# A state-space layer with a mixture of experts: the in-chunk product on two 64-column tiles, and a new order of ScalarE's and VectorE's steps

## The chip, the cores and the metric

The kernel runs on one core of one Trainium2 chip. The metric is the device time of one execution in microseconds; the time of a kernel is the median over its runs. A trace of one profiled execution shows when each engine's instructions ran. The engines are TensorE (PE, with its weight loads listed apart as PEld), VectorE (DVE), ScalarE (ACT), GpSimd (POOL) and SyncE (SP), and each takes its own instructions in program order.

## The reference

The input is 2 sequences of 2048 tokens with 256 channels. After a layer norm, a state-space block (64 heads of 64, state size 128) and a mixture of experts are added to it. The change lies in the state-space block. Cut to what matters:

```python
z, xBC, dt = split(xn @ W_in)
xBC = silu(sum(xp[:, k:k+L] * conv_w[k] for k in range(4)) + conv_b)   # causal convolution, 4 taps
x, Bt, Ct = split(xBC)
dt = clip(softplus(dt + dt_bias)); A = -exp(A_log); xdt = x * dt
Lmat = where(tril, exp(A_cs[l] - A_cs[s]), 0)
Y_diag = einsum('bcln,bcsn,bhcls,bcshp->bclhp', C, B, Lmat, xdt)      # within a chunk
Y_off  = C @ state_in * exp(A_cs)                                      # from the running state
y = (Y_diag + Y_off + x * D) * silu(z)
out = rmsnorm(y) * norm_weight @ W_out
```

## The kernel before

Stages A to D (about the first 500 us) make the norm, the expert part and what all heads share. Stage E, the function `scan` (line 1073), does the state-space block for one sequence after the other. It takes the 64 heads in 8 groups of 8 and each sequence in 16 chunks of 128 tokens. One **step** n is one chunk of one group; a loop of 4 turns (TURNS) holds 32 written-out steps, two groups, so a sequence has 128 steps and the kernel 256, of which half have an even n. Every engine has a function `step` with its own order of the same steps, and they meet by semaphores (`need`). Stages are shifted against each other: within step n TensorE works on the product of chunk n, the decays of n+2 and n+3, and the projection of x for n+5.

The pieces that the change and the prediction speak of:

- **TensorE, `step` (line 1595)**: `turn_x` (transposes x, L1542), `from_state` (psYo, L1550), `in_chunk` (psYd, L1558), in even steps `decay(n+2, 1)`, then `state` (psSO, L1566), `turn_y` (transposes y, L1573), `proj_z` (L1520), in even steps `decay(n+3, 0)`, then `proj_x` (L1509), `out_high` (L1587), one more `decay` (L1532) and `out_low` (L1592).
- **The decay loop**: `psSeg` is a single PSUM bank. TensorE's `decay` writes the exponents of 4 heads there, ScalarE's `decay` (L1299) takes the exponential in place, VectorE's `weigh` (L1403) multiplies with CB into `dec` in SBUF and raises `m_ok`. TensorE's next `decay` waits for that `m_ok`. Two such rounds make a chunk, so four a pair of steps.
- **`in_chunk`**: for each of 8 heads, the weighted decays (128 x 128, loaded as weights) times `xdt` (128 x 64), float32. The trace has 4096 such matmuls for 2048 products: a float32 product is two passes.
- **VectorE, `step` (line 1455)**: `tap_k` for taps 1 to 3 of chunk n+4's convolution (L1389, two halves each), `weigh`, `x_dt` (L1396), `y_state` (L1414), `y_sum` (L1420, adds the in-chunk product), `state` (L1431), `y_low` (L1438) and last `add_out` (L1444), which waits for TensorE's `out_low` of the same step.
- **ScalarE, `step` (line 1320)**: `first_tap` (L1283), `decay`, `x_tok` (copies the transposed x out of the bank psT, L1305), `silu_z` (L1295), `silu_x` (L1290), `squares` (L1318) and `y_high` (L1311). Between exponentials and silus it loads another table. TensorE's `turn_y` waits for `x_tok`, as both transposes use psT, and `proj_z(n+2)` for `silu_z(n+1)`.

What TensorE's decay waits for:

```python
need(pe, m_ok, 2 * at(G, n) + j)
```

Of the kernel before, what the change touches and what calls it, by code (L numbers as in the profile page):

```python
# [29 lines left out]
P = 128  # L30
# [14 lines left out]
SG = 2  # L45
# [1027 lines left out]
def scan(nc, sem, v, sq):  # L1073
# [59 lines left out]
    with nc.Block() as block:  # L1133
# [109 lines left out]
        @block.scalar  # L1243
        def _(act):
            for c in act_sems:
                act.sem_inc(c, CREDIT)
            act.sem_inc(wh_ok, 4 + KT)

            def load_z(g):

                need(act, wl_ok, 4 * g)
                act.dma_start(wst_k, W_in[:, bass.ds(g * GC, GC)].rearrange("(k p) n -> p k n", p=P)).then_inc(w_in, 16)

            def high_z(g, w, k):

                if k == 0:
                    act.wait_ge(w_in, 16 * (3 * g + 1))
                nc.scalar.copy(wz[w][hi][:, k, :], wst_k[:, k, :]).then_inc(wh_ok, 1)

            def high_out(g, w, i):  # L1260

                if i == 0:
                    act.wait_ge(w_in, 16 * (3 * g + 2))
                for t in range(2 * i, 2 * i + 2):
                    c0 = 4 * GW + t * 6 + KC + 1
                    ins = nc.scalar.activation(wo[w][hi][:, t, :], wst[:, t * HID:(t + 1) * HID], ACT.Copy, scale=gr[w][:, c0:c0 + 1])
                ins.then_inc(wh_ok, 1)

            def high_x(G, n, u):

                g = group(G, n) + 1
                act.wait_ge(w_in, 16 * (3 * g + 3))
                need(act, x_mm, TU * at(G, n + 5))
                c = slice(u * TU * P, (u + 1) * TU * P)
                nc.scalar.copy(wx[hi][:, :, c], wst_k[:, :, c]).then_inc(wh_ok, 1)

            def first_tap(G, q, j):
                if j == 0:
                    if q % NC == 0:
                        constants_in(act, G, q)  # L1280
                    need(act, x_ok, at(G, q) - 1)
                need(act, x_mm, TU * at(G, q) + j + 1)
                nc.scalar.activation(cacc[q % 2][:, j, :], x_bank(G, q, j)[:, 0:SEG], ACT.Identity,  # L1283
                                     scale=const(q, j, 0), bias=const(q, j, KC)).then_inc(tap0, 1)

            def silu_x(G, q):
                m = q // 2
                need(act, conv, TU * at(G, q) + TU)
                need(act, xt_mm, at(G, SG * m) - 2)
                nc.scalar.activation(xs[m % 2][:, TU * (q % 2):TU * (q % 2) + TU, :], cacc[q % 2][:, :, :], ACT.Silu).then_inc(x_ok, 1)  # L1290

            def silu_z(G, n):
                need(act, z_mm, at(G, n) + 1)
                need(act, yf_ok, at(G, n) - 2)
                nc.scalar.activation(zs[(n // SG) % 2][:, n % SG, :], psZ[:, :], ACT.Silu).then_inc(z_ok, 1)  # L1295

            def decay(G, n, j):
                need(act, seg_mm, 2 * at(G, n) + j + 1)
                nc.scalar.activation(psSeg[:, :, :], psSeg[:, :, :], ACT.Exp).then_inc(exp_ok, 1)  # L1299

            def x_tok(G, n):

                need(act, xt_mm, at(G, n) + 1)
                need(act, v2_ok, at(G, n) - 1)
                nc.scalar.copy(flat(xt[n % 2]), psT[:, :]).then_inc(xt_ok, 1)  # L1305

            def y_high(G, n):

                need(act, yt_mm, at(G, n) + 1)
                need(act, op_mm, at(G, n))  # L1310
                nc.scalar.copy(flat(yT[hi]), psT[:, :]).then_inc(yth_ok, 1)  # L1311

            def squares(G, n):

                need(act, yf_ok, at(G, n) + 1)
                need(act, sq_ok, at(G, n))
                col = at(G, n) + (sq * (NG + 1) + 1) * NC - 1
                nc.scalar.activation(junk[:, :], flat(y[(n + 1) % 2]), ACT.Square, accum_out=ssq[:, bass.ds(col, 1)]).then_inc(sq_ok, 1)  # L1318

            def step(G, n):  # L1320
                for u in range(2):
                    if chunk(n) == 10 + u:
                        high_x(G, n, u)
                if n % 2 == 0:
                    first_tap(G, n + 4, 0)
                    decay(G, n + 2, 0)
                    first_tap(G, n + 4, 1)
                    x_tok(G, n + 1)
                    squares(G, n)
                    decay(G, n + 2, 1)  # L1330
                    y_high(G, n)
                    decay(G, n + 3, 0)
                else:
                    decay(G, n + 2, 1)
                    first_tap(G, n + 4, 0)
                    first_tap(G, n + 4, 1)
                    silu_z(G, n + 1)
                    x_tok(G, n + 1)
                    silu_x(G, n + 3)
                    squares(G, n)  # L1340
                    silu_x(G, n + 4)
                    y_high(G, n)
                    silu_z(G, n + 2)
                if chunk(n) == 0:
                    load_z(group(G, n) + 1)
                for i in range(2):
                    if chunk(n) == 2 + i:
                        high_z(group(G, n) + 1, 1 - gpar(n), i)
                    if chunk(n) == 6 + i:
                        constants_in(act, G, n + NC)  # L1350
                        high_out(group(G, n) + 1, 1 - gpar(n), i)

            constants_in(act, 0, 0)
            for q in range(0, 4, 2):
                for u in (q, q + 1):
                    for j in range(TU):
                        first_tap(0, u, j)
                silu_x(0, q)
                silu_x(0, q + 1)
            silu_z(0, 0)  # L1360
            x_tok(0, 0)
            silu_z(0, 1)
            if sq:
                act.wait_ge(o_out, OUT_DONE * sq)
            for n in range(SG):
                for j in range(2):
                    decay(0, n, j)
            with act.Fori(0, TURNS) as G:
                for n in range(STEPS):
                    step(G, n)  # L1370
            squares(TURNS, 0)
            y_high(TURNS, 0)

        @block.vector
        def _(dve):
# [16 lines left out]
            def x_dt(G, n):  # L1392
                need(dve, xt_ok, at(G, n) + 1)
                need(dve, yd_mm, at(G, n) - 1)
                need(dve, xdec_ok, at(G, n) - 1)
                nc.vector.tensor_tensor(xdt[n % 2][:, :, :], xt[n % 2][:, :, :], per_head(n, 0), ALU.mult).then_inc(xdt_ok, 1)  # L1396

            def weigh(G, n, j):

                need(dve, exp_ok, 2 * at(G, n) + j + 1)  # L1400
                need(dve, yd_mm, at(G, n) - 3)
                d = dec[(n // SG) % 2][:, n % SG, HH * j:HH * j + HH, :]
                nc.vector.tensor_tensor(d, psSeg[:, :, :], CBT[:, chunk(n), :].unsqueeze(1).to_broadcast([P, HH, P]), ALU.mult).then_inc(m_ok, 1)  # L1403
# [51 lines left out]
            def step(G, n):  # L1455
                even = n % 2 == 0
                tap_k(G, n + 4, 1)
                if even:
                    weigh(G, n + 2, 0)
                else:  # L1460
                    weigh(G, n + 2, 1)
                tap_k(G, n + 4, 2)
                tap_k(G, n + 4, 3)
                x_dt(G, n + 1)
                y_state(G, n)
                y_sum(G, n)
                if even:
                    weigh(G, n + 2, 1)
                state(G, n)
                if even:  # L1470
                    weigh(G, n + 3, 0)
                y_low(G, n)
                for i in range(2):
                    if chunk(n) == 7 + i:
                        low_out(group(G, n) + 1, 1 - gpar(n), i)
                add_out(G, n)
# [17 lines left out]
        def _(pe):  # L1494
# [57 lines left out]
            def in_chunk(G, n):  # L1552
                need(pe, xdt_ok, at(G, n) + 1)
                need(pe, v_ok, at(G, n))
                for h in range(GH):
                    if h % HH == 0:
                        need(pe, m_ok, 2 * at(G, n) + h // HH + 1)
                    mm = nc.tensor.matmul(psYd[:, h, :], dec[(n // SG) % 2][:, n % SG, h, :], xdt[n % 2][:, h, :], start=True, stop=True)  # L1558
                mm.then_inc(yd_mm, 1)

            def state(G, n):
# [91 lines left out]
```

## Time and profile before

| | |
|---|---|
| median of 3 runs | 2985.57 us (2980.98 to 2985.9) |
| the profiled execution's own time | 2984.75 us |
| its span, first to last instruction | 2982.7 us |
| busy: PE, PEld | 2599.7 us (87%), 2179.2 us (73%) |
| busy: DVE, ACT, POOL | 2235.0 us (75%), 1767.1 us (59%), 1750.8 us (59%) |
| PE busy between 1000 and 1600 us | 584.04 of 600 us |

A busy PE is not a PE at its peak: matmuls are pipelined, the profile models their ends, and a matmul counts as busy for longer than it keeps the next one back. What a group of matmuls costs is therefore read from the start of its first to the start of the next group. In a steady stretch of stage E an odd step and an even step alternate, and the same times come back to within some hundredths of a microsecond in every turn.

### The profile page before, as it was taken

What the parts mean: (1) busy time and instruction counts of PE and PEld (TensorE: products, weight loads), DVE (VectorE), ACT (ScalarE), POOL (GpSimd) and SP (SyncE); (2) the same over time, 40 slices, a digit from 0 to 9 for tenths busy, and PEclk for the clock granted to TensorE, in tenths of its full rate; (3) what the DMA queues carried; (4) which work ended last, traced back from release to release, by engine and by line L of the source; (5) the groups of instructions that cost most, each with busy time, mean ns of one, the idle gap of its engine ahead of it and who ended that gap; (6) DMA issues with size and microseconds to landing.
All of it is one profiled execution on the core that took longest, in us unless ns stands there. A gap on an engine that the chain in (4) does not pass through costs nothing. (4 is left out here: it accounts for less than half of the span.)

```text
span 2982.7 us, 56939 instructions
## 1 busy us (share of the span) xinstructions
PE 2599.7 (87%) x17932; PEld 2179.2 (73%) x17933; DVE 2235.0 (75%) x4151; ACT 1767.1 (59%) x3188; POOL 1750.8 (59%) x1484
## 2 busy tenths in 40 slices
PE   4408655999999999999999769999999999999997
PEld 3407544888788878887888658888888788888886
DVE  7797424878787878787878758787878787878786
ACT  2301214666666666666666556666666676766664
POOL 3291773666566656665666536665666566666664
PEclk9756787999999999999999979999999999999999
DMA  5500686000000000000000130000000000000001
GB/s 186 195 7 36 158 178 165 18 14 17 15 17 14 17 15 17 14 17 15 17 14 17 46 121 18 15 17 15 17 15 17 15 17 14 18 15 17 14 18 58
DMA packets 98274, 121.75 MB, mean 41 GB/s; under 512 B 13222, under 2 KB 75344, under 8 KB 97104
## 3 DMA queue, kind: packets, MB, share of 16 engines
q1 hardware_dynamic: 81900, 95.51, 10.0%
q0 software_dynamic: 10256, 13.11, 2.6%
q10 hardware_dynamic: 5780, 9.02, 1.0%
q8 instruction: 163, 2.67, 0.4%
q14 instruction: 175, 1.43, 0.2%
HBM read 83.38 MB, written 42.61 MB: 42 GB/s over the span
## 5 line engine op out<-in xcount | busy, mean ns | idle before, releaser
L1206 POOL TENSOR_TENSOR xdec<-xdt,gr 128x512 f32<-128x512 f32 x258 | 269.4, 1044 | 941.1 <-DVE xdt L1396 941.1
L1389 DVE SCALAR_TENSOR_TENSOR conv<-psX,gr,conv 128x256 f32<-128x256 f32 x1560 | 665.2, 475 | 74.4 <-ACT conv L1283 73.6
L1299 ACT ACTIVATE psSeg<-psSeg 128x512 f32<-128x512 f32 x520 | 302.7, 582 | 590.2 <-PE psSeg L1532 586.9
L1558 PEld LDWEIGHTS psYd<-xdt,dec 128*128 128x128 f32 x4096 | 501.5, 194 | 114.7 <-issue 114.7
L1558 PE MATMUL psYd<-xdt,dec 128*128 128x64 f32 x4096 | 490.1, 273 | 0.0
L1403 DVE TENSOR_TENSOR dec<-psSeg,CBT_e 128x512 f32<-128x512 f32 x520 | 354.9, 682 | 89.3 <-ACT psSeg L1299 89.3
L1444 DVE TENSOR_TENSOR acc<-acc,psSO 128x256 f32<-128x256 f32 x258 | 108.2, 419 | 361.6 <-PE psSO L1592 361.6
L1223 POOL TENSOR_TENSOR y<-y,zs 128x512 f32<-128x512 f32 x256 | 330.6, 1291 | 20.1
L1220 POOL TENSOR_TENSOR y<-y,xt 128x512 f32<-128x512 f32 x256 | 330.1, 1289 | 0.0
L1283 ACT ACTIVATE conv<-psX,gr 128x256 f32<-128x256 f32 x520 | 277.7, 562 | 25.9 <-PE psX L1509 16.8
L1509 PE MATMUL psX<-xn_hi,wx_hi 128*128 128x260 f32 x1048 | 225.4, 297 | 65.2 <-issue 64.4
L1210 POOL TENSOR_TENSOR xt<-xt,gr 128x512 f32<-128x512 f32 x258 | 269.3, 1044 | 0.0
L1566 PE MATMUL psSO<-xdec,Btok_e 128*128 128x512 f32 x480 | 255.2, 613 | 0.0
L1532 PE MATMUL psSeg<-segR,segL 91*128 91x256 bf16 x1044 | 207.2, 280 | 52.5 <-DVE dec L1403 45.1
L1550 PE MATMUL psYo<-S,CT_e 128*128 128x512 f32 x480 | 245.7, 594 | 0.0
L1215 POOL TENSOR_TENSOR Sd<-S,gr 128x512 f32<-128x512 f32 x224 | 239.3, 1068 | 0.0
L1573 PEld LDWEIGHTS psT<-ident,y 128*128 128x128 f32 x1032 | 128.6, 142 | 140.7 <-issue 70.1
L1509 PEld LDWEIGHTS psX<-xn_hi,wx_hi 128*128 128x128 f32 x1048 | 171.3, 191 | 80.0 <-issue 64.9
L1509 PE MATMUL psX<-xn_lo,wx_hi 128*128 128x260 f32 x1048 | 212.1, 284 | 0.0
L1509 PE MATMUL psX<-xn_hi,wx_lo 128*128 128x260 f32 x1048 | 212.1, 284 | 0.0
L1311 ACT CAST yT_hi<-psT 128x512 fp32r<-128x512 f32 x258 | 150.9, 585 | 96.5 <-PE psT L1573 96.5
L1520 PE MATMUL psZ<-wz_hi,xn_hi 128*128 128x512 f32 x520 | 186.1, 439 | 8.0 <-ACT zs L1295 8.0
(245 smaller groups left out, 5792.6 us busy)
## 6 DMA issues: line engine op xcount, KB each, us to landing
wgu<-in_L_ffn_w_gate_up SPq DMA_DIRECT2D x32, 256.0 KB, 3.1
wst<-in_L_attn_W_in ACTq DMA_DIRECT2D x16, 512.0 KB, 3.6
wst<-in_L_attn_W_out SPq DMA_DIRECT2D x16, 512.0 KB, 3.9
wst<-in_L_attn_W_in SPq DMA_DIRECT2D x16, 512.0 KB, 3.6
gr<-grp_dram SPq DMA_DIRECT2D x18, 272.0 KB, 2.8
grp_dram<-grp SPq DMA_DIRECT2D x1, 4352.0 KB, 14.9
odd_dram<-zrow SPq DMA_DIRECT2D x1, 4224.0 KB, 27.3
segL<-acs_dram SPq DMA_DIRECT2D x264, 12.0 KB
```

What stands on the lines that cost most here:

```text
L1206: nc.gpsimd.tensor_tensor(xdec[n % 2][:, :, :], xdt[n % 2][:, :, :], per_head(n, 2), ALU.mult).then_inc(xdec_ok, 1)
L1210: nc.gpsimd.tensor_tensor(xt[n % 2][:, :, :], xt[n % 2][:, :, :], bc_h(d), ALU.mult).then_inc(xD_ok, 1)
L1220: nc.gpsimd.tensor_tensor(y[n % 2][:, :, :], y[n % 2][:, :, :], xt[n % 2][:, :, :], ALU.add).then_inc(v2_ok, 1)
L1223: nc.gpsimd.tensor_tensor(flat(y[n % 2]), flat(y[n % 2]), zs[(n // SG) % 2][:, n % SG, :], ALU.mult).then_inc(yf_ok, 1)
L1283: nc.scalar.activation(cacc[q % 2][:, j, :], x_bank(G, q, j)[:, 0:SEG], ACT.Identity, scale=const(q, j, 0), bias=const(q, j, KC)).then_inc ...
L1299: nc.scalar.activation(psSeg[:, :, :], psSeg[:, :, :], ACT.Exp).then_inc(exp_ok, 1)
L1389: nc.vector.scalar_tensor_tensor(cacc[q % 2][:, j, :], x_bank(G, q, j)[:, k:k + SEG], const(q, j, k), cacc[q % 2][:, j, :], ALU.mult, ALU. ...
L1403: nc.vector.tensor_tensor(d, psSeg[:, :, :], CBT[:, chunk(n), :].unsqueeze(1).to_broadcast([P, HH, P]), ALU.mult).then_inc(m_ok, 1)
L1509: mm = nc.tensor.matmul(x_bank(G, q, j)[:, 0:SEG + KC], wx[w][:, k, c0:c0 + P], xn[x][:, k, t0:t0 + SEG + KC], start=(i == 0 and k == 0), ...
L1550: nc.tensor.matmul(flat(psYo), CT[:, chunk(n) * P:chunk(n) * P + P], flat(S[n % 2]), start=True, stop=True).then_inc(yo_mm, 1)
L1558: mm = nc.tensor.matmul(psYd[:, h, :], dec[(n // SG) % 2][:, n % SG, h, :], xdt[n % 2][:, h, :], start=True, stop=True)
L1566: nc.tensor.matmul(psSO[:, :], Btok[:, chunk(n), :], flat(xdec[n % 2]), start=True, stop=True).then_inc(st_mm, 1)
```

## The change

`in_chunk` issues two products per head in place of one. Each loads 64 of the 128 columns of the weighted decays and writes 64 of the 128 partitions of psYd. The semaphore is still raised by the last. ScalarE in even steps does both halves of the first tap before the exponential, and the second exponential before the squares; in odd steps it copies x out before it does z. VectorE in even steps puts the first `weigh` behind taps 2 and 3, and `y_sum` behind the second `weigh`. Nothing else changes.

```diff
                 if n % 2 == 0:
                     first_tap(G, n + 4, 0)
+                    first_tap(G, n + 4, 1)
                     decay(G, n + 2, 0)
-                    first_tap(G, n + 4, 1)
                     x_tok(G, n + 1)
+                    decay(G, n + 2, 1)
                     squares(G, n)
-                    decay(G, n + 2, 1)
                     y_high(G, n)
                     decay(G, n + 3, 0)
                 else:
                     decay(G, n + 2, 1)
                     first_tap(G, n + 4, 0)
                     first_tap(G, n + 4, 1)
+                    x_tok(G, n + 1)
                     silu_z(G, n + 1)
-                    x_tok(G, n + 1)
...
                 tap_k(G, n + 4, 1)
-                if even:
-                    weigh(G, n + 2, 0)
-                else:
+                if not even:
                     weigh(G, n + 2, 1)
                 tap_k(G, n + 4, 2)
                 tap_k(G, n + 4, 3)
+                if even:
+                    weigh(G, n + 2, 0)
                 x_dt(G, n + 1)
                 y_state(G, n)
-                y_sum(G, n)
                 if even:
                     weigh(G, n + 2, 1)
+                y_sum(G, n)
                 state(G, n)
...
-                    mm = nc.tensor.matmul(psYd[:, h, :], dec[(n // SG) % 2][:, n % SG, h, :], xdt[n % 2][:, h, :], start=True, stop=True)
+                    for t0 in (0, P // 2):
+                        mm = nc.tensor.matmul(psYd[t0:t0 + P // 2, h, :], dec[(n // SG) % 2][:, n % SG, h, t0:t0 + P // 2],
+                                              xdt[n % 2][:, h, :], start=True, stop=True)
```

On VectorE, in the middle of an even step (conv is a tap, dec a `weigh`), there stood before:

```order
L1403 TENSOR_TENSOR dec<-psSeg,CBT_e 128x512
L1099 ISA
L1389 SCALAR_TENSOR_TENSOR conv<-psX,gr,conv 128x256
L1099 REGISTER_ALU
L1389 SCALAR_TENSOR_TENSOR conv<-psX,gr,conv 128x256
L1099 REGISTER_ALU
L1389 SCALAR_TENSOR_TENSOR conv<-psX,gr,conv 128x256
L1099 REGISTER_ALU
L1389 SCALAR_TENSOR_TENSOR conv<-psX,gr,conv 128x256
L1099 REGISTER_ALU
L1396 TENSOR_TENSOR xdt<-xt,gr 128x512
```

and in the changed kernel, from the third of these taps on:

```order
L1389 SCALAR_TENSOR_TENSOR conv<-psX,gr,conv 128x256
L1099 REGISTER_ALU
L1389 SCALAR_TENSOR_TENSOR conv<-psX,gr,conv 128x256
L1403 TENSOR_TENSOR dec<-psSeg,CBT_e 128x512
L1099 REGISTER_ALU
L1396 TENSOR_TENSOR xdt<-xt,gr 128x512
L1414 TENSOR_TENSOR y<-psYo,gr 128x512
L1403 TENSOR_TENSOR dec<-psSeg,CBT_e 128x512
L1420 TENSOR_TENSOR y<-psYd,y 128x512
```

The first `weigh` has moved behind four tap instructions, and the second one ahead of `y_sum`.

On ScalarE, from the odd step's `silu_z` to its second `silu_x` (zs is z, xt the copy of x), there stood before:

```order
L1283 ACTIVATE conv<-psX,gr 128x256
L1295 ACT_TABLE_LOAD
L1295 ACTIVATE zs<-psZ 128x512
L1305 COPY xt<-psT 128x512
L1290 ACTIVATE xs<-conv 128x512
```

and now:

```order
L1283 ACTIVATE conv<-psX,gr 128x256
L1305 COPY xt<-psT 128x512
L1295 ACT_TABLE_LOAD
L1295 ACTIVATE zs<-psZ 128x512
L1290 ACTIVATE xs<-conv 128x512
```

The copy now stands ahead of the table load and of z.

## Rows read from the trace of the kernel before

**Rows 1.** Busy time by stretch, stage E: us, engines' busy time, granted PE clock, DMA, GB/s

```profile
600.00:1000.00 400.00, 389.85 (x2647) 326.49 (x2646) 312.86 (x604) 272.36 (x489) 249.73 (x221) 1.00 0.06 16
```

**Rows 2.** Timeline of PE, an even step: start us, us, engine, line, names, shapes, count

```profile
933.87 1.89 PE L1558 MATMUL psYd<-xdt,dec 128*128 128x64 f32 x16
935.60 0.38 PE L1532 MATMUL psSeg<-segR,segL 91*128 91x256 bf16 x2
...
938.05 0.63 PE L1520 MATMUL psZ<-wz_hi,xn_lo 128*128 128x512 f32 x2
938.79 0.39 PE L1532 MATMUL psSeg<-segR,segL 91*128 91x256 bf16 x2
```

**Rows 3.** Timeline of DVE, the same even step

```profile
933.89 0.68 DVE L1403 TENSOR_TENSOR dec<-psSeg,CBT_e 128x512 f32<-128x512 f32 x1
934.49 1.65 DVE L1389 SCALAR_TENSOR_TENSOR conv<-psX,gr,conv 128x256 f32<-128x256 f32 x4
936.06 0.68 DVE L1396 TENSOR_TENSOR xdt<-xt,gr 128x512 f32<-128x512 f32 x1
...
938.05 0.68 DVE L1403 TENSOR_TENSOR dec<-psSeg,CBT_e 128x512 f32<-128x512 f32 x1
```

**Rows 4.** Timeline of PE, the odd step before it

```profile
924.99 1.89 PE L1558 MATMUL psYd<-xdt,dec 128*128 128x64 f32 x16
926.72 1.08 PE L1566 MATMUL psSO<-xdec,Btok_e 128*128 128x512 f32 x2
...
927.99 0.71 PE L1520 MATMUL psZ<-wz_hi,xn_hi 128*128 128x512 f32 x2
```

**Rows 5.** Timeline of ACT, the same odd step

```profile
924.94 1.28 ACT L1295 ACT_TABLE_LOAD   x1
926.23 0.60 ACT L1295 ACTIVATE zs<-psZ 128x512 f32<-128x512 f32 x1
926.73 0.58 ACT L1305 COPY xt<-psT 128x512 f32<-128x512 f32 x1
927.19 0.64 ACT L1290 ACTIVATE xs<-conv 128x512 f32<-128x512 f32 x1
```

**Rows 6.** Groups by line, PE's weight loads, whole run: busy us, mean ns, idle before

```profile
L1558 PEld LDWEIGHTS psYd<-xdt,dec 128*128 128x128 f32 x4096 | 501.5, 194 | 114.7 <-issue 114.7
L1532 PEld LDWEIGHTS psSeg<-segR,segL 91*128 91x128 bf16 x1044 | 71.1, 105 | 124.5 <-DVE dec L1403 109.0 <-issue 2.3
```

**Rows 7.** Timeline of the weight loads of `in_chunk`, the odd step of rows 4

```profile
924.99 1.75 PEld L1558 LDWEIGHTS psYd<-xdt,dec 128*128 128x128 f32 x15 [0.24 <-issue]
```

**Rows 8.** Timelines of PE and PEld around a 64-column product (L745) in stage C

```profile
293.44 0.27 PE L745 MATMUL cs<-tri,t 128*64 128x128 f32 x1
293.64 0.14 PEld L755 LDWEIGHTS tab<-ids,hot 128*128 128x128 bf16 x1 [0.17 <-issue]
...
295.60 0.21 PE L755 MATMUL tab<-ids,hot 128*128 128x3 bf16 x1
295.74 0.13 PEld L745 LDWEIGHTS cs<-tri,t 128*64 128x64 f32 x1
```

**Rows 9.** The same two timelines between two 128-column products in stage C

```profile
280.26 0.27 PE L755 MATMUL tab<-ids,hot 128*128 128x3 bf16 x2
...
280.33 0.22 PEld L741 LDWEIGHTS cs<-t,after 128*128 128x128 f32 x1
```

**Rows 10.** Timeline of PEld, a run of the shortest load and matmul pairs (L755)

```profile
293.68 2.04 PEld L755 LDWEIGHTS tab<-ids,hot 128*128 128x128 bf16 x31
```

**Rows 11.** Timelines of DVE and PE, an even step that opens a group (chunk 0)

```profile
952.10 0.68 DVE L1403 TENSOR_TENSOR dec<-psSeg,CBT_e 128x512 f32<-128x512 f32 x1
...
956.20 0.39 PE L1532 MATMUL psSeg<-segR,segL 91*128 91x256 bf16 x2 [0.17 <-DVE dec L1403]
```

**Rows 12.** Timelines of DVE and PE, the even step of chunk 10

```profile
896.58 0.48 DVE L1389 SCALAR_TENSOR_TENSOR conv<-psX,gr,conv 128x256 f32<-128x256 f32 x1 [1.01 <-ACT conv L1283]
896.98 0.68 DVE L1403 TENSOR_TENSOR dec<-psSeg,CBT_e 128x512 f32<-128x512 f32 x1
...
901.88 0.39 PE L1532 MATMUL psSeg<-segR,segL 91*128 91x256 bf16 x2 [1.07 <-DVE dec L1403]
```

**Rows 13.** Timeline of PE, the odd step that closes a group (chunk 15)

```profile
945.79 0.66 PE L1573 MATMUL psT<-ident,y 128*128 128x128 f32 x4 [0.48 <-ACT xt L1305]
```

## The prediction

> **What bounds the kernel now.** I began with the busy time by stretch: from 600 to 1000 us, all of it stage E, PE is busy 389.85 of 400 us at a granted clock of 1.00, which is the 2.4 GHz level, and DVE 312.86 [rows 1]. PE is the line that everything else must fit beside. Next come the timelines of one pair of steps. In the odd step PE's groups follow each other without a gap: whatever it is given more there, the step is longer by that, and whatever it is spared, shorter. In the even step there is one gap: its last z matmuls start at 938.05, two with 0.23 us between their starts, so they have streamed by 938.50, and the decay that follows starts at 938.79 [rows 2]. It had to wait for VectorE's `weigh`, which runs from 938.05 to 938.73 [rows 3]. So the even step ends with a wait of 0.29 us on a chain DVE to PE, and over the run PE's decays wait 109 us of load time for `weigh` [rows 6]. An even step is thus set by VectorE's order as much as by TensorE's work, and I cost the change against these two paths: the odd step by what `in_chunk` takes, the even step by when the two `weigh` come.
>
> **The tiles.** `in_chunk` now takes 1.73 us from its first matmul to the next group (924.99 to 926.72 [rows 4]) for 16 passes, 0.108 each. What sets that pace is the load: 15 loads in 1.75 us, the last of them 0.19 long, start 0.11 apart [rows 7], although only 64 columns are streamed. A load of 64 float32 columns lasts 0.13 us [rows 8], one of 128 columns 0.194 [rows 6]; 64 columns are thus worth about 0.055. The changed kernel has 32 loads of 64 columns. If they follow one another as the loads do now, 32 x 0.055 is 1.76 us: nothing won, nothing lost. No row shows two tiles side by side, so I take this value, because in every row that I read a load begins only after the one before it.
>
> What the rows do show is a price for going from 128 to 64 columns and back. Between two products of 128 columns the next load starts with the last matmul: the second L755 matmul starts near 280.33, the load of L741 at 280.33 [rows 9]. Into a 64-column product the load starts 0.14 after the last matmul's start (295.60 to 295.74), and out of it 0.20 after (293.44 to 293.64), of which 0.11 is that matmul's own streaming [rows 8]. So each crossing drains the array, 0.09 to 0.14 us, and the load behind it is no longer hidden. I take 0.18 for the way in (0.13 and the first 64-column load, 0.055) and 0.09 for the way out: 0.27 per step, at least 0.2, at most 0.36.
>
> In the odd step this is all on the path. 112 of the 128 odd steps are ordinary: 112 x 0.27 = **+30.2 us**.
>
> **x ahead of z.** In an ordinary odd step the copy ends at 927.31 (926.73 + 0.58) and z at 926.83 [rows 5]; the state product streams until about 927.6 and z's bank is asked for at 927.99 [rows 4]. Neither holds PE, so the exchange gains nothing, and z, later by the 0.46 of the copy (926.73 to 927.19), ends at 927.29, still in time. In the 16 odd steps that close a group there is no state product to cover it, and PE waits 0.48 for the copy [rows 13]. That goes; the tiles cost 0.27 there too: 16 x -0.21 = **-3.4 us**.
>
> **VectorE's order in the even step.** The first `weigh` starts at 933.89 and now runs behind four taps, 1.57 us (934.49 to 936.06): from 935.46 to 936.14 [rows 3]. PE sees a `weigh` 0.06 after its end (938.73 to 938.79 [rows 2, 3]), so `decay(n+2, 1)` starts at 936.20, where it started at 935.60 as soon as `in_chunk` was done. PE takes its work in order, so state, `turn_y` and `proj_z` stand behind that wait. Those take 2.90 us (935.60 to 938.50), so PE comes to the next decay at 939.10 in place of 938.79. The second `weigh`, moved ahead of `y_sum`, is done by about 938.1, so the old wait of 0.29 goes, but it no longer matters. Net +0.31 per even step. The price of the tiles is hidden here: with it `in_chunk` ends at 935.87, still before 936.20. By the same reason a faster `in_chunk` gains nothing in an even step. 96 ordinary even steps: **+29.8 us**.
>
> Two even steps of a group differ. In chunk 0 there is no state to read and PE arrives early: the `weigh` of 952.10 ends 1.57 later, at 954.35, PE goes on at 954.41 and comes to the next decay at 957.31 in place of 956.20 [rows 11]: 16 x 1.11 = **+17.8 us**. In chunk 10 ScalarE rounds weights first, the second half of the first tap is behind the exponential, and VectorE idles 1.01 us for it; `weigh` starts at 896.98 and the later decay at 901.88 [rows 12]. With both first taps ahead this idle goes: `weigh` starts at 896.98 - 1.01 + 1.57 = 897.54, ends at 898.22, and the later decay comes at 898.28 + 2.90 = 901.18: 16 x -0.70 = **-11.2 us**. In all other steps both first taps early gain nothing, since the taps run behind `add_out`, which waits for PE's `out_low`.
>
> GpSimd and SyncE get no other work. The squares come later in the even step, and nothing on PE waits for them before the next step but one.
>
> **The sum.** 30.2 - 3.4 + 29.8 + 17.8 - 11.2 = +63 us against the profiled execution's own time of 2984.75 us (0.8 below the median of the runs, 2985.57): **3048 us**. With 0.2 to 0.36 for the crossings it is 3039 to 3058.
>
> **The rivals.**
>
> *The two tiles load and multiply at the same time (not slower).* Then the 32 passes take half, 0.87 us, and with the crossings `in_chunk` takes 1.14, 0.59 less. The place is the odd step, 112 x -0.59 = -66 us. In the closing steps z, which ends 0.46 later, leaves some 0.4 to gain: -6 us. The even steps still cost 29.8 + 17.8 - 11.2 = +36 us, as they wait for `weigh`. Sum -36: 2948 us. It decides from the point where `in_chunk` with its crossings takes under 1.46 us (0.27 x 112 + 6 pays the 36), that is, where a pass takes under 0.037 us. For it: the two products of a head use different columns and different partitions. Against it: loads in the trace stand in line, and PE starts its instructions in order. In between lies a partial overlap, 2965 to 3005 us. The Trainium skill, "TensorEngine Tiling (Array Packing)", section "Key Properties", has this rule: different tiles can load weights and run matmuls in parallel. By that rule the time would be that of this rival; no row here shows it either way.
>
> *The tiles cost nothing (the crossings are hidden or do not occur).* The odd steps stay, the closing ones gain 0.4: 2984.75 + 36 - 6 = 3015 us. Against it stand rows 8 and 9.
>
> *The pair of load and matmul has a floor.* The shortest pairs in the trace, 3 columns streamed, come 0.062 us apart (31 loads in 2.04 us, the last 0.18 long [rows 10]). Twice the instructions at that pace: 32 x 0.062 = 1.98, with crossings 2.25, 0.52 more per odd step: +58, and 36 for the even ones: about 3080 us. Rows 10 read their weights with a stride, so the floor need not hold here.
>
> **How the numbers follow.** My forecast (3035 to 3062) has 0.38, the free tiles 0.11, the floor 0.13, the full overlap 0.25, and the partial one 0.13, of which 0.06 is faster, 0.05 the same and 0.02 slower. About 0.2%, 6 us, is what a measurement can tell from no change. That makes faster 0.31, the same 0.05, slower 0.64. Cases of both signs are in it, so the range reaches from 2948 to 3080, and the likeliest case's own range is 3035 to 3062.
>
> **What would show it.** Right: `in_chunk` near 2.0 us in odd steps, with a gap before its first load and behind its last matmul; in even steps PE idle before the decay right behind `in_chunk`, released by `weigh`, and none before the next decay; ordinary pairs of steps longer by 0.58 us; chunk 10 shorter. Wrong on the tiles: the start to start of `in_chunk` under 1.46 us. Wrong on VectorE's order: no idle of PE at `decay(n+2, 1)`.

## The result, and the profile after

| | before | changed kernel |
|---|---|---|
| median of 18 runs each | 2986.02 us | 2978.0 us |
| range of the runs | 2980.98 to 2991.13 | 2965.63 to 2984.35 |
| profiled execution, own time | 2984.75 us | 2976.38 us |
| its span | 2982.7 us | 2974.2 us |
| busy PE, PEld | 2599.7, 2179.2 us | 2461.4, 1961.1 us |

The changed kernel takes 0.9971 of the time before (95% interval 0.9961 to 0.9981): about 8 us faster, where 3048 us was forecast. The time lies in the range that was given, on the other side of no change.

The busy time by stretch, with the granted clock behind the engines, and below it the timeline of PE in an odd and the following even step, are read against [rows 1, 2, 4]:

```profile
600.00:1000.00 400.00, 367.76 (x3357) 291.47 (x3358) 313.64 (x609) 274.50 (x497) 250.65 (x222) 1.00 0.06 16
```

```profile
922.14 1.02 PE L1550 MATMUL psYo<-S,CT_e 128*128 128x512 f32 x2
923.10 1.15 PE L1559 MATMUL psYd<-xdt,dec 128*64 128x64 f32 x32
924.18 1.12 PE L1568 MATMUL psSO<-xdec,Btok_e 128*128 128x512 f32 x2
925.14 0.60 PE L1575 MATMUL psT<-ident,y 128*128 128x128 f32 x4
...
931.45 1.15 PE L1559 MATMUL psYd<-xdt,dec 128*64 128x64 f32 x32
933.69 0.39 PE L1532 MATMUL psSeg<-segR,segL 91*128 91x256 bf16 x2 [1.09 <-DVE dec L1403]
...
936.15 0.62 PE L1520 MATMUL psZ<-wz_hi,xn_lo 128*128 128x512 f32 x2
936.62 0.40 PE L1532 MATMUL psSeg<-segR,segL 91*128 91x256 bf16 x2
```

PE is no longer full: 367.76 of 400 us. In the odd step `in_chunk` takes 1.08 us to the next group (923.10 to 924.18) in place of 1.73. In the even step it is as short, and then PE stands idle 1.09 us for VectorE's `weigh` before it may do the decay; the next decay, which used to wait, no longer does. The timeline of the weight loads in the same odd step shows where the time went, against [rows 7]:

```profile
923.10 1.01 PEld L1559 LDWEIGHTS psYd<-xdt,dec 128*64 128x64 f32 x32 [0.76 <-issue]
```

Thirty-two loads take 1.01 us, the last of them 0.14 long: they start 0.028 us apart on average, half of the 0.055 that one load of 64 columns was put at. Read one by one, the starts come in pairs, the two of a pair 0.007 us apart, and a new pair every 0.058. The 0.76 in front, 0.24 in [rows 7], is idle time of the loads: on the way in nothing is loaded ahead while the last matmul of psYo still streams. VectorE's timeline has the even step's end and the two `weigh`, against [rows 3]:

```profile
921.91 0.42 DVE L1444 TENSOR_TENSOR acc<-acc,psSO 128x256 f32<-128x256 f32 x1 [1.19 <-PE psSO L1594]
...
930.26 0.42 DVE L1444 TENSOR_TENSOR acc<-acc,psSO 128x256 f32<-128x256 f32 x1 [1.46 <-PE psSO L1594]
930.60 2.44 DVE L1389 SCALAR_TENSOR_TENSOR conv<-psX,gr,conv 128x256 f32<-128x256 f32 x6
932.96 0.68 DVE L1403 TENSOR_TENSOR dec<-psSeg,CBT_e 128x512 f32<-128x512 f32 x1
...
934.75 0.68 DVE L1403 TENSOR_TENSOR dec<-psSeg,CBT_e 128x512 f32<-128x512 f32 x1
...
940.14 0.42 DVE L1444 TENSOR_TENSOR acc<-acc,psSO 128x256 f32<-128x256 f32 x1 [1.19 <-PE psSO L1594]
```

From one `add_out` (L1444) to the next is a step: 8.35 us the odd one, 9.88 the even one, where 8.88 and 9.55 stood before. The first `weigh` runs from 932.96 to 933.64 and PE's decay starts at 933.69.

Step lengths read this way over the whole trace, summed over the 16 groups (minus: faster), tell where the 8 us come from. The two steps that open a sequence have no `add_out` before them and are left out of the measured column:

| steps | forecast | measured |
|---|---|---|
| odd, chunks 1, 3, 5, 11, 13 (80) | +21.6 | -39.7 |
| odd, chunks 7 and 9 (32) | +8.6 | -1.8 |
| odd, chunk 15 (16) | -3.4 | -6.3 |
| even, chunks 2, 4, 6, 12, 14 (80) | +24.8 | +23.1 |
| even, chunk 8 (16) | +5.0 | +13.2 |
| even, chunk 0 (16, of which 14 measured) | +17.8 | +13.6 |
| even, chunk 10 (16) | -11.2 | -12.3 |

The even steps came out at +37.6 us, where +36.4 was forecast; the odd ones at -47.8, where +26.8 was forecast. That the even sum came so near is in part luck: chunk 8 is 8 us over its forecast, and the other groups are 7 under theirs.

### The profile page after: what moved, and what is told of

The parts are those of the page before. It is cut to its first block and busy times, and to the rows that moved or that the text cites. A ratio compares the mean times of both kernels' runs of the same rounds, so it can differ in the third digit from the quotient of the medians.

```text
span 2974.2 us, 65132 instructions
## 1 busy us (share of the span) xinstructions
PE 2461.4 (83%) x22029; PEld 1961.1 (66%) x22029; DVE 2214.7 (74%) x4151; ACT 1758.9 (59%) x3188; POOL 1749.3 (59%) x1484
## 5 line engine op out<-in xcount | busy, mean ns | idle before, releaser
L1389 DVE SCALAR_TENSOR_TENSOR conv<-psX,gr,conv 128x256 f32<-128x256 f32 x1560 | 653.4, 477 | 56.7 <-ACT conv L1283 45.8
L1559 PEld LDWEIGHTS psYd<-xdt,dec 128*64 128x64 f32 x8192 | 260.5, 138 | 184.9 <-issue 184.9
L1444 DVE TENSOR_TENSOR acc<-acc,psSO 128x256 f32<-128x256 f32 x258 | 108.4, 420 | 312.5 <-PE psSO L1594 312.5
L1559 PE MATMUL psYd<-xdt,dec 128*64 128x64 f32 x8192 | 295.9, 225 | 0.0
L1568 PE MATMUL psSO<-xdec,Btok_e 128*128 128x512 f32 x480 | 264.6, 633 | 0.0
L1532 PEld LDWEIGHTS psSeg<-segR,segL 91*128 91x128 bf16 x1044 | 60.6, 99 | 247.6 <-DVE dec L1403 199.5
L1520 PE MATMUL psZ<-wz_hi,xn_hi 128*128 128x512 f32 x520 | 190.8, 449 | 16.6 <-ACT zs L1295 16.6
```

The source lines that it names most:

```text
L1389: nc.vector.scalar_tensor_tensor(cacc[q % 2][:, j, :], x_bank(G, q, j)[:, k:k + SEG], const(q, j, k), cacc[q % 2][:, j, :], ALU.mult, ALU. ...
L1532: mm = nc.tensor.matmul(psSeg[:, :, 64 * half:64 * half + 64], segL[m % 2][:, half, t0:t0 + P], segR[m % 2][:, HH * j:HH * j + HH, t0 + 64 ...
L1559: mm = nc.tensor.matmul(psYd[t0:t0 + P // 2, h, :], dec[(n // SG) % 2][:, n % SG, h, t0:t0 + P // 2], xdt[n % 2][:, h, :], start=True, sto ...
L1568: nc.tensor.matmul(psSO[:, :], Btok[:, chunk(n), :], flat(xdec[n % 2]), start=True, stop=True).then_inc(st_mm, 1)
```

## The experiments

All eight ran beside the kernel before, four on one chip (2988.45 us there) and four on another (2988.43). The theory after the result: **A**, two tiles load and multiply side by side and spare 0.5 us, which only the odd steps can use, because the even steps now wait for VectorE's late first `weigh`. Each expectation says what A means for its run; the rival, B, differs from one experiment to the next.

| run | median, us | ratio to before, 95% interval |
|---|---|---|
| e1_tiles_only | 2960.43 | 0.9913 (0.9881 to 0.9946) |
| e2_order_only | 3015.2 | 1.0086 (1.0052 to 1.0120) |
| e3_weigh_back | 2828.99 | 0.9472 (0.9441 to 0.9502) |
| e4_tiles_in_turn | 3027.42 | 1.0132 (1.0099 to 1.0164) |
| e5_z_first | 2854.91 | 0.9543 (0.9524 to 0.9562) |
| e6_ysum_first | 2914.39 | 0.9747 (0.9728 to 0.9765) |
| e8_four_tiles | 2832.39 | 0.9477 (0.9455 to 0.9499) |
| e9_order_no_tiles | 2929.79 | 0.9784 (0.9754 to 0.9814) |

### The two parts of the change, each alone

The kernel before with the tiles, all orders as they were:

```diff
-                    mm = nc.tensor.matmul(psYd[:, h, :], dec[...][:, n % SG, h, :], ...)
+                    for t0 in (0, P // 2):
+                        mm = nc.tensor.matmul(psYd[t0:t0 + P // 2, h, :], dec[...][:, n % SG, h, t0:t0 + P // 2], ...)
```

> Only the two tiles; ScalarE's and VectorE's orders as before the change. Theory A (tiles overlap and are worth 0.51 us a step, but only odd steps can use it, because an even step ends on VectorE's second product): even steps stay at 9.55 us, odd steps go from 8.88 to about 8.6, as the transpose of y now waits for the copy of x; about 2955 us. Theory B (every step gains the 0.51): about 2855 us.

It took 2960.43 us: A. Odd steps 8.66, even steps 9.55, the latter just as before the change. Two rows of its timelines, of PE and of PEld, show what holds it:

```profile
916.46 0.39 PE L1532 MATMUL psSeg<-segR,segL 91*128 91x256 bf16 x2 [0.69 <-DVE dec L1403]
```

```profile
923.52 0.42 PEld L1575 LDWEIGHTS psT<-ident,y 128*128 128x128 f32 x4 [0.90 <-ACT xt L1305]
```

In the even step the profile shows PE idle 0.69 us for the second `weigh`, where it marks no idle time in [rows 2]: what `in_chunk` spares goes into that wait. In the odd step the transpose of y waits for the copy of x: its loads stand idle 0.90 us for it in an ordinary step, so that 0.22 of the 0.52 us is left of the gain.

The changed kernel with the product in one piece again:

```diff
-                    for t0 in (0, P // 2):
-                        mm = nc.tensor.matmul(psYd[t0:t0 + P // 2, h, :], ...)
+                    mm = nc.tensor.matmul(psYd[:, h, :], dec[...][:, n % SG, h, :], ...)
```

> Only the new orders; the in-chunk product in one piece of 128 columns as before. Theory A (the late first product of VectorE holds TensorE in even steps): even steps 9.87 us, odd ones 8.88, about 3015 us or a little more where the clock falls behind a long wait. Theory B (the new orders cost nothing or gain by themselves): 2986 us or less.

It took 3015.2 us: A. Odd steps 8.88, even steps 9.88. So alone the tiles gain 28 us and the orders lose 27; together they gave 8 us of gain.

### What the tiles are worth, and why

In the changed kernel, the 8 heads of the first tile, then the 8 of the second:

```diff
-                for h in range(GH):
-                    if h % HH == 0:
-                        need(...)
-                    for t0 in (0, P // 2):
+                for t0 in (0, P // 2):
+                    for h in range(GH):
+                        if h % HH == 0:
+                            need(...)
```

> The changed kernel, but all 8 heads of the first tile, then all 8 of the second, so that neighbours in the queue use the same tile. Theory A (the gain is that neighbouring products in different tiles load and run at the same time): 32 passes at about 0.055 us, 1.75 us, odd steps about 9.1, even steps still 9.88 as the wait covers it: about 3060 us. Theory B (a product of 64 columns is short by itself): in-chunk product 1.08 us as in the changed kernel, 2978 us.

It took 3027.42 us, and its timeline of PE has, in an odd step:

```profile
914.03 1.90 PE L1559 MATMUL psYd<-xdt,dec 128*64 128x64 f32 x32
915.86 1.12 PE L1568 MATMUL psSO<-xdec,Btok_e 128*128 128x512 f32 x2
```

The same 32 passes take 1.83 us (914.03 to 915.86) where neighbours share a tile, and 1.08 where they don't. So A: a product of 64 columns is not short by itself; two of them in different tiles run side by side when they are neighbours in the queue. Within one tile a new pass starts every 0.058 us, as often as a pair does in the changed kernel. The total is 33 us under the expectation: the ordinary odd steps take 9.12 us, as A had it, but against the changed kernel chunks 7 and 9 grew by 10 us in all, where 0.75 us for each of the 32 would be 24, and the chunk 8 steps are 12 us shorter in sum, as none of them ran at a lower clock (these steps come below, under chunk 8). Against e2, which has the same orders and one piece, an odd step is 0.24 longer (9.12 to 8.88): as the passes are no faster here, that is the price of the two crossings, put at 0.27 in the forecast.

### VectorE's order

The changed kernel with the first `weigh` ahead of taps 2 and 3 again, and nothing else:

```diff
-                if not even:
+                if even:
+                    weigh(G, n + 2, 0)
+                else:
                     weigh(G, n + 2, 1)
                 tap_k(G, n + 4, 2)
                 tap_k(G, n + 4, 3)
-                if even:
-                    weigh(G, n + 2, 0)
```

> The changed kernel, but VectorE's first product in even steps stands ahead of taps 2 and 3 again; all else of the change stays. Theory A: TensorE no longer waits at the decay behind the in-chunk product, the next decay waits for the second product, ready 5.43 us into the step, and the even step takes 5.45 + 3.32 = 8.77 us in place of 9.88; odd steps stay at 8.36; 128 x -1.1 gives about 2840 us. Theory B (some other wait, of ScalarE or GpSimd, takes its place): 2900 us or more.

It took 2828.99 us, 0.9472 of the time before: A, 11 us better than it said, and the shortest of all versions here. Odd steps 8.37, even steps 8.75. Its busy time by stretch and its timeline of PE in an even step:

```profile
600.00:1000.00 400.00, 391.54 (x3569) 309.69 (x3568) 333.52 (x647) 292.65 (x529) 265.43 (x236) 1.00 0.06 17
```

```profile
909.09 1.15 PE L1559 MATMUL psYd<-xdt,dec 128*64 128x64 f32 x32
910.17 0.39 PE L1532 MATMUL psSeg<-segR,segL 91*128 91x256 bf16 x2
...
912.63 0.62 PE L1520 MATMUL psZ<-wz_hi,xn_lo 128*128 128x512 f32 x2
913.12 0.39 PE L1532 MATMUL psSeg<-segR,segL 91*128 91x256 bf16 x2
```

The decay follows `in_chunk` at once, and the second one comes almost without a wait: PE is busy 391.54 of 400 us again, with less to do in each step.

From here, `y_sum` ahead of the second `weigh`, as it stood before the change:

```diff
                 y_state(G, n)
+                y_sum(G, n)
                 if even:
                     weigh(G, n + 2, 1)
-                y_sum(G, n)
```

> As e3_weigh_back, but VectorE adds the in-chunk product ahead of the second product of the even step, as before the change. Theory A (the even step now ends on that second product): ready 6.2 us into the step in place of 5.4, even steps 9.55 us again in place of 8.76, about 87 us more, near 2916 us. Theory B (its place does not matter): 2829 us.

2914.39 us, even steps 9.54: A. The exchange is worth 85 us once the first `weigh` is in its place. In the changed kernel it could give nothing, though no run shows it: there the second `weigh` ends at 935.43, PE comes to the next decay at 936.62, and a `y_sum` of 0.69 us ahead of it would still fit.

And e3 with the product in one piece:

```diff
-                    for t0 in (0, P // 2):
-                        mm = nc.tensor.matmul(psYd[t0:t0 + P // 2, h, :], ...)
+                    mm = nc.tensor.matmul(psYd[:, h, :], dec[...][:, n % SG, h, :], ...)
```

> As e3_weigh_back, but the in-chunk product in one piece of 128 columns. Theory A (order and tiles help only together, since the one frees VectorE's path and the other TensorE's): odd steps 8.88, even steps 9.28 us, bound by TensorE, about 2932 us. Theory B (the gains add up: e3's 160 us less the 28 of the tiles alone): about 2856 us.

2929.79 us, odd steps 8.88, even steps 9.27: A. In an ordinary even step there the profile marks no wait of PE at either decay. Tiles alone gain 28 us and this order alone 59 us, both together 159 us.

### ScalarE's exchange, and four tiles

e3 with z ahead of x in odd steps:

```diff
-                    x_tok(G, n + 1)
                     silu_z(G, n + 1)
+                    x_tok(G, n + 1)
```

> As e3_weigh_back, but ScalarE does z ahead of x in odd steps as before the change. Theory A (with the shorter in-chunk product the transpose of y comes before the copy of x is out, so that x ahead of z is worth something now): odd steps 8.6 to 8.65 us in place of 8.37, about 30 us more, near 2863 us. Theory B (the exchange is covered as it was before): 2829 us.

2854.91 us, odd steps 8.66: A, though 26 us and not 30. The groups of waits between 600 and 1000 us (engine, line, waited for, us in total, times, longest) name it; e3 has no such row:

```profile
PEld psT L1575 <- ACT xt L1305: 21.8, 23, 1.3
```

e3 with four tiles of 32 columns:

```diff
-                    for t0 in (0, P // 2):
-                        mm = nc.tensor.matmul(psYd[t0:t0 + P // 2, h, :], dec[...][:, n % SG, h, t0:t0 + P // 2], ...)
+                    for t0 in range(0, P, P // 4):
+                        mm = nc.tensor.matmul(psYd[t0:t0 + P // 4, h, :], dec[...][:, n % SG, h, t0:t0 + P // 4], ...)
```

> As e3_weigh_back, but four tiles of 32 columns in place of two of 64. Theory A (with two tiles side by side, streaming the 64 columns of xdt, 0.055 us a pass, sets the pace, and no load any more): 16 rounds at the same pace, 2829 us within 8. Theory B (the loads still set it and halve again): in-chunk product about 0.4 us shorter, odd steps about 7.95 us, near 2780 us.

2832.39 us, against 2828.99 for e3 on the other chip: A, no gain. Odd steps 8.33 in place of 8.37, some 3 us over the run; in the profiled run the chunk 0 steps were 10 us longer in sum than in e3, several of them at a lower clock, so a gain of that size would not show. Its timeline of PE in an even step:

```profile
908.19 1.10 PE L1559 MATMUL psYd<-xdt,dec 128*32 128x64 f32 x64
909.22 0.39 PE L1532 MATMUL psSeg<-segR,segL 91*128 91x256 bf16 x2
```

64 passes in 1.03 us (908.19 to 909.22) where 32 took 1.08. The loads come in fours, 0.007 us apart, and still a new round starts only every 0.056 us. That is near the 0.055 in which 64 float32 columns were taken to stream, and the number of instructions is not what holds it: of each round 0.036 us pass between the last load of four and the first of the next.

## Why the prediction was wrong, step by step

**The tiles: wrong, and this decided the sign.** The step that failed is "I take this value, because in every row that I read a load begins only after the one before it". Those rows were all loads of one and the same tile, and so said nothing of two. The changed kernel and e4 show both: in the same tile the passes stay in line, 1.83 us, in different tiles they overlap, 1.08 us. The forecast had 1.76 us and the crossings for it, the rival that it held at 0.25 had 0.87 and the crossings. What one load in line takes was right: e4's 0.058 a pass is near the 0.055, though that is half of the 0.11 in [rows 7] and not, as it says, 0.194 less 0.13, which is 0.064. The Trainium skill, "TensorEngine Tiling (Array Packing)", section "Key Properties", which says that different tiles can load and multiply in parallel, agrees with the trace: the pairs start 0.007 us apart.

**The crossings: right.** 0.27 forecast, 0.24 measured (e4 against e2). The way in is plain in the changed kernel: psYo to psYd takes 0.96 us (922.14 to 923.10), 0.87 before (924.12 to 924.99, the start of [rows 4]'s `in_chunk`):

```profile
924.12 1.02 PE L1550 MATMUL psYo<-S,CT_e 128*128 128x512 f32 x2
```

**VectorE's order: right.** The even step was to grow by 0.31 and grew by 0.33, by the wait that was named, and the price of the tiles was hidden there. Chunk 10 came as forecast. Of chunk 0 only the sum came near, by luck. The forecast took all 16 for steps in the middle of a turn of the loop, like the one in [rows 11]. Of the 8 that are, 4 grew by 1.1 us, just as forecast, and 4 by 2.7 to 2.8, at a mean granted clock of 0.85 in place of 1.00. The others open a turn: they took 11.5 to 16.6 us before, some at a lower clock, and the 6 measured ones came out 1.8 us shorter in sum; what sets these stays open. That a faster `in_chunk` would gain nothing in an even step held as well: e2 and the changed kernel both have 9.88.

**x ahead of z: right for the kernel with a slow product only.** In the ordinary steps it was costed at nothing because the copy was covered; with the product 0.5 us shorter the cover is gone, and e5, which undoes it in e3, shows it to be worth 26 us there. In the closing steps (chunk 15) it gave 0.4 us, with the product in one piece (e2) as with tiles, so the 0.27 that was taken off there for the tiles did not come.

**The rival's size: too large.** It gave 2948 us. It took 0.59 for every one of 112 odd steps; 0.52 came, and chunks 7 and 9 gained almost nothing. In chunk 7 VectorE rounds output weights ahead of `add_out`, and the step takes 9.3 us in every kernel here. 32 steps at 0.59 less the 1.8 that came are 17 us, and 80 steps at 0.59 less the 39.7 that came are 7.5; chunk 8, next, cost 8 more than it had there, and the other groups gave 7 back.

**Chunk 8: not foreseen.** VectorE is late there by that rounding, so the same wait of PE is 2.03 us, where an ordinary even step has 1.09. The timeline of PE in one such step:

```profile
580.79 0.39 PE L1532 MATMUL psSeg<-segR,segL 91*128 91x256 bf16 x2 [2.03 <-DVE dec L1403]
...
582.66 1.20 PE L1520 MATMUL psZ<-wz_hi,xn_hi 128*128 128x512 f32 x2
583.66 1.05 PE L1520 MATMUL psZ<-wz_lo,xn_hi 128*128 128x512 f32 x2
```

The z products start 1.00 us apart (582.66 to 583.66) where 0.55 is usual. The busy time by stretch, just behind the wait here and in the same place one group later, gives the granted clock as the first number behind the engines' times:

```profile
580.79:585.40 4.61, 4.61 (x15) 3.16 (x16) 2.94 (x5) 1.79 (x4) 3.91 (x4) 0.63 0.02 4
729.20:733.80 4.60, 4.59 (x29) 3.59 (x30) 3.57 (x7) 2.38 (x5) 3.88 (x4) 1.00 0.00 0
```

0.63 in the one, a mix of the two levels, and 1.00 in the other. Of the 16 chunk 8 steps, 9 take 11.4 to 11.5 us, each at a mean granted clock of 0.85, and 7 take 10.2, each at 1.00: the lower clock made 12 of the 13.2 us. The wait is 2.0 us in all 16. In e2 it is 0.86 us and in e4 0.54, and there all 32 take 10.2 us at a clock of 1.00. That the long wait lets the clock fall fits these rows, but no run changed the wait alone, and why 7 of 16 were spared stays open.

## What to carry to other kernels

Rows about one resource don't price two of them used at once: where the trace never shows the new case, the sign may hang on that one number, and a kernel that issues the same instructions in another order (e4) settles it. When two engines hand work to each other in turn, a gain on one shows only as far as the other's order lets it: tiles alone gave 28 us, the order alone 59, both 159, and the wrong order ate the tiles. Before a product is moved back on one engine, look at what stands in line behind it on the engine that waits.

## What the runs showed of the hardware

Two column tiles of 64 take 32 float32 load and multiply passes in 1.08 us when neighbours are in different tiles and 1.83 when they are in the same. Four tiles of 32 columns take 1.03 for 64 such passes, hardly better, with 64 columns streamed: a round takes 0.056 to 0.058 us, whether it holds one pass of a 64-column tile, two of them, or four passes of 32-column tiles. A round trip from 128-column products to 64-column ones and back costs 0.24 us.
